# The gate's chain on VectorE in a two-layer decoder: one multiplication less, and one operation in another form

## The edit

The softmax was written twice, once to SBUF (`g_soft`) and once to PSUM (`gates(i, 2)`), so that the mask operation read one operand from each. Now it is written once, and the mask operation reads `g_soft` for both operands; its result moves from `gates(i, 3)` to `gates(i, 2)`. The guard against a sum of zero, (sum == 0) + sum, is written as a `scalar_tensor_tensor` with a constant scalar and the sum as a second tensor, where it was a `tensor_scalar` whose second scalar came from a tile. The number of drains and the planner's durations are the same.

```diff
                 dve.tensor_scalar(g_soft[:], gates(i, 1), g_rec[:], None, ALU.mult)
-                dve.tensor_scalar(gates(i, 2), gates(i, 1), g_rec[:], None, ALU.mult)
-                dve.drain()
-                dve.scalar_tensor_tensor(out=gates(i, 3), in0=gates(i, 2), scalar=THRESHOLD, in1=g_soft[:],
+                dve.drain()
+                dve.scalar_tensor_tensor(out=gates(i, 2), in0=g_soft[:], scalar=THRESHOLD, in1=g_soft[:],
                                          op0=ALU.is_ge, op1=ALU.mult, accum_out=g_keptsum[:])
                 dve.drain()
-                dve.tensor_scalar(g_guarded[:], g_keptsum[:], 0.0, g_keptsum[:], ALU.is_equal, ALU.add)
+                dve.scalar_tensor_tensor(out=g_guarded[:], in0=g_keptsum[:], scalar=0.0, in1=g_keptsum[:],
+                                         op0=ALU.is_equal, op1=ALU.add)
                 dve.drain()
                 dve.reciprocal(g_rec2[:], g_guarded[:])
                 dve.drain()
                 if i:
                     dve.wait_ge(x_full, full(i - 1, "moe.gT"))
-                dve.tensor_scalar(g_weight[:, 0:EXPERTS], gates(i, 3), g_rec2[:], None, ALU.mult)\
+                dve.tensor_scalar(g_weight[:, 0:EXPERTS], gates(i, 2), g_rec2[:], None, ALU.mult)\
                     .then_inc(emptied(i, "moe.g")[0], 1)
```

## The program it belongs to

```python
x = x + _L1_ffn_ref(_layernorm(x), gate_w, gate_b, expert_w, expert_b)

def _L1_ffn_ref(inputs, gate_w, gate_b, expert_w, expert_b):
    THRESHOLD = 0.1
    x = inputs.reshape(-1, d)
    gate_logits = jax.nn.softmax(x @ gate_w + gate_b, axis=-1)      # 8 experts
    selected = (gate_logits >= THRESHOLD).astype(x.dtype)
    weights = gate_logits * selected
    wsum = jnp.sum(weights, axis=-1, keepdims=True)
    weights = weights / jnp.where(wsum == 0, jnp.ones_like(wsum), wsum)
    out = jnp.zeros(...)
    for e in range(E):
        out = out + weights[:, e:e + 1] * (x @ expert_w[e] + expert_b[e])
```

## Where the time went without the edit

| | |
|---|---|
| median of 3 runs | 557.07 us (553.48 to 557.24) |
| profiled execution, its own time | 553.48 us |
| its span | 551.8 us |
| mean granted TensorE clock | 0.986 of full |
| TensorE busy | 517.2 us (94%) |
| VectorE busy | 400.4 us (73%), 904 instructions |
| ScalarE busy | 436.4 us (79%) |
| GpSimd busy | 384.0 us (70%) |

### Its profile

The page is one execution under the profiler, slowest core; times in us unless marked ns, Lnnn a source line. Parts: engine busy times, 40 slices in busy tenths (PEclk is TensorE's granted clock), DMA queues, the critical chain, the costliest instruction groups (busy, mean ns, idle before and its releaser), DMA issues.

```text
span 551.8 us, 15960 instructions
## 1 busy us (share of the span) xinstructions
PE 517.2 (94%) x5506; PEld 414.7 (75%) x5506; DVE 400.4 (73%) x904; ACT 436.4 (79%) x1154; POOL 384.0 (70%) x566
## 2 busy tenths in 40 slices
PE   4999879899999999999999999999999999999774
PEld 3777557587888887878878878788787877867751
DVE  1655858877878787878888777979786767666542
ACT  3678777899888888988898888888887888887731
POOL 5356548877587878787887786777777757666442
PEclk9999999999999999999999999999999999999995
DMA  6800000000000000000000000000000000000000
GB/s 198 303 2 2 1 1 2 3 1 2 2 4 5 2 7 3 6 2 8 2 6 3 7 1 7 3 6 3 1 7 2 6 2 7 6 3 7 1 5 10
DMA packets 6462, 8.95 MB, mean 16 GB/s; under 512 B 1008, under 2 KB 4848, under 8 KB 6384
## 3 DMA queue, kind: packets, MB, share of 16 engines
q1 hardware_dynamic: 6384, 7.94, 4.3%
HBM read 6.50 MB, written 1.05 MB: 14 GB/s over the span
## 4 chain that ended last, share of the span: by engine, by line
PE 73%; issue 7%; POOL 5%; POOLq 5%; ACT 4%; DVE 3%; DVEq 1%; SPq 1%; DMA 1%; ACTq 0%
PE X L952 13%; PE S L1008 10%; PE X L1044 8%; PE S L995 8%; PE X L1035 7%; PE X L1092 6%; PE S L982 5%; PE S L1128 4%; POOL w_low_self L572 3%; PE X L1146 2%; PE X L1055 2%; PE X L1021 2%; ACT diff_cross L649 2%; POOLq L544 1%; PE X L1023 1%
## 5 line engine op out<-in xcount | busy, mean ns | idle before, releaser
L572 POOL TENSOR_TENSOR w_low_self<-w_self 128x1024 f16<-128x1024 f32 x64 | 120.6, 1895 | 48.0 <-ACT w_self L638 28.5
L649 ACT ACTIVATE diff_cross<-S,row_max_cross 128x128 f32<-128x128 f32 x384 | 103.9, 410 | 7.1 <-DVE row_max_cross L769 7.1
L577 POOL TENSOR_TENSOR diff_cross<-diff_cross,e_rec_cross 128x1024 f32<-128x1024 f32 x48 | 90.9, 1898 | 14.1 <-DVE e_rec_cross L778 13.3
L769 DVE TENSOR_REDUCE row_max_cross<-S 128x8 f32<-128x1024 f32 x48 | 58.2, 1216 | 24.6 <-PE S L995 24.3
L776 DVE TENSOR_REDUCE e_sum_cross<-diff_cross 128x8 f32<-128x1024 f32 x48 | 58.3, 1215 | 10.0 <-ACT diff_cross L649 9.8
L658 ACT ACTIVATE w_cross<-S 128x1024 f32<-128x1024 f32 x48 | 49.7, 1049 | 6.2 <-PE S L1008 5.8
L995 PE MATMUL S<-kT_cross,qT_cross 64*128 64x128 f32 x768 | 52.5, 281 | 1.1 <-ACT diff_cross L649 0.6
L796 DVE SCALAR_TENSOR_TENSOR w_self<-S,s_bound 128x1024 f32<-128x1024 f32 x32 | 37.7, 1217 | 21.8 <-PE S L982 21.7
L1008 PE MATMUL S<-ident,diff_cross 128*128 128x128 f32 x384 | 50.5, 277 | 3.1 <-POOL diff_cross L577 1.7
L1035 PE MATMUL X<-w_cross,v_cross 128*64 128x128 f32 x768 | 50.3, 277 | 2.2 <-issue 2.2
L1035 PEld LDWEIGHTS X<-w_cross,v_cross 128*64 128x64 f32 x768 | 41.2, 137 | 14.4 <-issue 9.6
(11 more groups left out here) (156 smaller groups left out, 1295.2 us busy)
## 6 DMA issues: line engine op xcount, KB each, us to landing
out_dram<-x_all SPq DMA_DIRECT2D x16, 64.0 KB, 1.5
x_all<-in_x SPq DMA_DIRECT2D x1, 768.0 KB, 7.1
cT_all<-in_ctx SPq DMA_DIRECT2D x1, 768.0 KB, 9.0
e_k<-in_e_k SPq DMA_DIRECT2D x1, 512.0 KB, 4.6
e_v<-in_e_v SPq DMA_DIRECT2D x1, 512.0 KB, 5.6
e_q<-in_e_q SPq DMA_DIRECT2D x1, 512.0 KB, 8.8
e_o<-in_e_o SPq DMA_DIRECT2D x1, 512.0 KB, 9.5
m_w<-in_m_w SPq DMA_DIRECT2D x1, 512.0 KB, 8.6
```

The lines of the kernel that those rows point to most:

```text
L572: pool.tensor_tensor(L.w_low[u][:], L.w[u][:], halves(L.w[u][:]), ALU.subtract)\
L577: pool.tensor_tensor(L.diff[u][:].rearrange("p (h k) -> p h k", h=UNIT), L.e[u][:].rearrange("p (h k) -> p h k", h=UNIT), L.e_rec[:, u, :] ...
L649: last = act.activation(L.e[u][:, P * p:P * (p + 1)], S_[:, P * p:P * (p + 1)], ACT.Exp, bias=L.row_max[:, u, p:p + 1])
L769: dve.tensor_reduce(L.row_max[:, u, :], group(i, turn)[:].rearrange("p (h k) -> p h k", h=UNIT), AX_X, ALU.max, negate=True).then_inc(L.ma ...
```

## Forecast, written ahead of the run

TensorE, busy 94% of the span, was taken as the bound. Savings of 0.18 to 0.2 us a sequence, about 3 us over 16, would yield 0 to 1 us, say 0.5, from 557.07: predicted 556.5 us, range 553 to 558.5.

## Timing with the edit

Slower: a run takes 1.0% more time than it did.

| | before | after |
|---|---|---|
| median | 557.03 us (553.09 to 557.50, 17 runs) | 561.45 us (557.50 to 563.33, 17 runs) |
| ratio | 1 | 1.0102 (95% interval 1.0082 to 1.0124) |
| profiled execution, its own time | 553.48 us | 560.63 us |
| its span | 551.8 us | 558.9 us |
| VectorE busy | 400.4 us | 410.9 us |

What follows compares the result with a forecast made beforehand.

Steps and rivals of the forecast that it cites:

- The duplicate multiplication is worth about 0.14 us a sequence: Gate weights on VectorE: dropping the second multiplication into PSUM shortens the chain by about 0.14 us in each of 16 sequences.
- Almost none of that saving reaches the end: Whole kernel: of about 3 us saved on VectorE, 0 to 1 us, say 0.5, was expected as gain.
- The guard in its new form takes 175 ns or a little less: Gate guard on VectorE: 214 ns before, 175 ns as SCALAR_TENSOR_TENSOR, saving about 0.04 us, up to 0.06 if SBUF reads quicker.
- the mask, whose first operand moves to SBUF, keeps its price: Gate mask on VectorE: the operation changes only where it reads its first operand; no change of time was reckoned.
- The strongest way to a slower end: Mask and guard, reading SBUF only, each held 0.3 us by GpSimd: about 564 us, unlikely; slower by over 1% had 0.03.
- VectorE has slack: Mid-kernel: VectorE has slack on average, and what it gains is mostly taken up by waits for TensorE.

## Looking back

### Why the prediction was wrong

**Main cause of the slowdown, shown.** The two rewritten operations of the gate, the mask that keeps the weights above the threshold and the guard against a sum of zero, each take both tensor inputs from SBUF (one tile, named twice), and such an operation on VectorE waited until the wide GpSimd operation under way had ended. The wait made the mask 550 ns long in the mean where it had 175, and the guard 657 ns where the form takes 159 undisturbed: 14.0 us over the 16 sequences. With one operand of each moved to PSUM, and the number, form and size of the operations kept, all records were short (172 and 160 ns at most) and the kernel took 556.75 us, a ratio of 1.0015 (0.9984 to 1.0045) to the kernel before. With plain VectorE work of 14.0 us in the same sequences instead, it took 562.42 us, a ratio of 1.0126 (1.0071 to 1.0181), where the change has 1.0102 (1.0082 to 1.0124). From the first gate to the thirteenth, where the granted clock was 1.00 in every profiled execution, the change cost 5.2 us, the kernel with one operand of each in PSUM 0.0 and the plain delay 4.1. So VectorE's lateness accounts for four fifths of the loss; the rest, 1.1 us, is open.

The Trainium skill, "SBUF — State Buffer", section "Who interferes with whom", states that "a DVE instruction with two SBUF inputs contends with a GpSimd instruction that reads SBUF", and that an instruction with at most one SBUF input, outside the modes that use two ports, does not. The traces agree: in the second sequence the guard with two SBUF inputs ended at 184.55 us with the GpSimd operation that ended at 184.54, and with one input in PSUM it took 0.16 us within the same GpSimd operation.

Point by point:

- *The duplicate multiplication is worth about 0.14 us a sequence, the rewritten guard 0.04 more, together some 3 us of VectorE.* Right where nothing disturbed it: without the contention VectorE was busy for 397.5 us instead of 400.4.
- *Almost none of that saving reaches the end, since TensorE hardly waits for the gate.* Right: with the saving alone the ratio was 1.0015, not told from 1, and from the first gate to the thirteenth it brought 0.0 us.
- *The guard in its new form takes 175 ns or a little less, and the mask, whose first operand moves to SBUF, keeps its price.* This is the step that failed: they took 657 and 550 ns in the mean. Both prices came from a row whose operation read one operand from PSUM and one from SBUF, 175 ns. Moving that operand to SBUF was taken as free or even as a gain, and without it there was no measurable loss. With only the guard rewritten, on one element per partition, the kernel was slower by a ratio of 1.0065 (1.0032 to 1.0097); with only the mask reading twice from SBUF the ratio was 1.0017 (0.9986 to 1.0047).
- *The strongest way to a slower end: the two operations are held up by the busy GpSimd, by 0.3 us each, which would give about 564 us, unlikely for 8 elements.* The mechanism was named and dismissed by the wrong measure. The width of the VectorE operation was no protection, since it waited for what was left of the other's operation: the guard, with one element per partition, took up to 1.82 us and the mask, with 8, up to 1.63. GpSimd's two wide operations of 1.9 us were under way for 120.6 + 90.9 of 551.8 us, 38% of the span, so hits on some of the 32 operations, of up to that length, were possible; 11 were stretched by over 0.3 us. The mean hold-up was 14.0 / 32 = 0.44 us an operation, more than the 0.3 assumed, and only a part reached the end.
- *VectorE has slack, so what happens to it in mid-kernel is mostly absorbed.* Half right. From the first mask to the end the profiled executions differ by 5.4 us, against 14.0 us of stretch and some 3 us saved. In the second to fourth sequence a stretch of about 1.5 us lengthened the distance to the next mask by 0.4 to 0.6 us. In the fifth, with the same stretch, it went from 31.70 to 33.15 us, and in the eleventh, where mask and guard together were stretched by 2.0 us, from 17.54 to 19.28 us (31.91 and 17.89 in the kernel with one operand of each in PSUM, so some 1.2 and 1.4 us are the stretch's); there TensorE's score matmuls waited 0.9 us for the group of PSUM that the late weighing of the experts still held. So here a small saving and a delay weren't worth the same: 2.9 us less work on VectorE brought nothing, 14.0 us more cost 4 to 5 us.

The guard alone costs more than the mask alone, 3.0 us against 1.0 from the first gate to the thirteenth, in one profiled execution of each; the intervals of their ratios overlap. The two make 4.0 of the 5.2 us of both together; where the rest comes from, and why 6.0 us of stretched masks cost so little, was not tried. The spread of the runs of one kernel is as large as the effect and follows the clock that TensorE was granted: the kernel before took 552.15 us at a mean of 0.994 and 557.92 at 0.977. At 0.977 the kernel with the plain delay took 562.33 to 562.66 us, and at 0.98 the changed one took 560.81 to 563.38 where the kernel before took 557.18, so the loss isn't one of the clock.

### What to carry to other kernels

Before two operands of a VectorE operation are brought together in SBUF, look at what GpSimd does at that time: if it works in long pieces, price the operation by what is left of such a piece and not by its own width. Here the operations read one tile twice; two different tiles were not tried. An apparently redundant copy in PSUM, as the second softmax here, can be what keeps a chain free of GpSimd; if the copy is to go, take another operand that is in PSUM already (here the exponentials, whose scale cancels). Read an operation's price from a row with the same form and size and also with the same memories.

### What the runs showed of the hardware that was not expected

- Whether an operation is hit is a matter of hundredths of a microsecond. A mask that began 0.13 us before the recorded end of one GpSimd operation and 0.09 us ahead of the next ran in 0.18 us, the guard 0.31 us later took 1.69. All six stretched masks ended 0.03 us behind the record of the GpSimd operation and all five stretched guards 0.01 to 0.02 us behind it; undisturbed they take 0.175 and 0.159 us. From these an estimate: VectorE went on some 0.15 us before the end of GpSimd's record.
- A scalar read from a tile isn't counted like a tensor: a TENSOR_SCALAR whose tensor and scalar were both the same SBUF column took 214 ns in all 16 sequences of the kernel before, in ten of them with a wide GpSimd operation under way.
- Not every GpSimd record stands in the way. This is after, VectorE and then GpSimd at the seventh sequence: the mask ran in 0.18 us within a GpSimd operation on one column, recorded as 0.55 us long.

```profile
337.45 0.18 DVE L847 SCALAR_TENSOR_TENSOR X<-g_soft 128x8 f32<-128x8 f32 x1
...
337.76 0.16 DVE L850 SCALAR_TENSOR_TENSOR g_guarded<-g_keptsum 128x1 f32<-128x1 f32 x1
```

```profile
337.22 0.55 POOL L545 TENSOR_TENSOR rstd_ffn<-var_eps_ffn,minus_half 128x1 f32<-128x1 f32 x1
```

- Reading out the accumulator took 139 ns in the mean into SBUF and 92 ns into PSUM (with the sum in PSUM and the rest of the mask operation alike but for one input).
